# Transposed input and a second bank for the G products in a fused cross-attention and feed-forward kernel

## The chip, the cores and the metric

The kernel runs on one core of a Trainium2 chip. The metric is the device time of one execution in microseconds. A profiled execution is compared with unprofiled ones: its span is the time from its first to its last instruction, and its own time is a little longer. PE is TensorE (matrix products and transposes), PEld its weight loads, ACT is ScalarE, DVE is VectorE, POOL is GpSimd, SP starts the DMAs.

## The reference

64 batches, each with 128 tokens of 128 numbers and 77 context rows of 96 numbers; 16 heads of 64:

```python
def _layernorm(x, axis=-1, eps=1e-05):
    m = jnp.mean(x, axis=axis, keepdims=True)
    v = jnp.var(x, axis=axis, keepdims=True)
    return (x - m) / jnp.sqrt(v + eps)
...
        sim = jnp.einsum('bhid,bhjd->bhij', q, k) * SCALE
        attn = jax.nn.softmax(sim, axis=-1)
        out = jnp.einsum('bhij,bhjd->bhid', attn, v)
        out = out.transpose(0, 2, 1, 3).reshape(B, Nq, INNER_DIM)
        return out @ Wo + bo
...
            scale = 127.0 / jnp.clip(jnp.max(jnp.abs(x), axis=-1, keepdims=True), 1e-05)
            xq = jnp.clip(jnp.round(x * scale), -128.0, 127.0) / scale
...
        gate = jax.nn.silu(_bitlinear(x, w_gate))
        up = _bitlinear(x, w_up)
        return _bitlinear(gate * up, w_down)
    x = x + _L0_xattn_ref(_layernorm(x, axis=-1), ctx_768, ...)
    x = x + _L0_ffn_ref(_layernorm(x, axis=-1), L0_ffn_w_gate, L0_ffn_w_up, L0_ffn_w_down)
```

`_bitlinear` rounds its input to 8 bits by row and its weights to -1, 0 or 1 times their mean magnitude; the hidden width is 512.

## The kernel before

The four attention matrices are folded into two per head: A = Wk Wq^T (96x128) and Wv Wo (96x128). So the scores are LN(x) times G, with G = A^T ctx, and the output is probabilities times V' with V' = ctx Wv Wo. Every such product is made of three single-pass products on numbers split in a leading part (`hi`) and a rest (`lo`). Where a tile is split, ScalarE writes `hi` and VectorE or GpSimd subtracts.

The work is a software pipeline over steps i = 0 to 67 (`steps`). In step i the kernel does, all in one instruction stream per engine, written out by hand: the scores of batch i (`make_scores`, nine products in three banks of PSUM, the accumulator memory of TensorE), its maximum, shift, exponential and sums; for batch i-1 the transposes of the probabilities (`transpose_p`), the projection on V' (`project`) and `add_y`; for batch i-2 the second normalisation, the 8-bit rounding and the gate and up products; for i-3 the silu and the hidden rounding; for i-4 the transposes of the hidden rows (`transpose_h`), the down product and `add_down`. Besides, each step makes a quarter of G for the next group of four batches (`make_next_g(0)` to `(3)`) and two or three fills of V' (`make_v`): two in even steps, three in odd ones. V' goes through DRAM (`store_v`, `load_v`). k is the place of a batch in its group of four.

There are eight banks: three for scores (where y, the transposed x and the normalised second x also sit), one for G (`g_ps`), one for V' and three `free_ps` for the transposed probabilities, gate and up; `free_ps[2]` holds the transposed hidden rows and the down product. A G product is read twice by ScalarE (lines 495 and 519: `g_hi`, then the full copy) before the next may be written; GpSimd makes `g_lo` from the copies (L413).

For x, the kernel before loads token rows (`x_in`), VectorE takes mean and variance (`stats_pair`, at k = 1 and 2), GpSimd subtracts the mean (L375) and scales (L382) for four batches at once, TensorE transposes one batch a step (`transpose_next_x`, L913), ScalarE writes `xt_hi` (L486) and VectorE `xt_lo` (L650); the next scores wait for that. The order of every engine is the order of the calls at the end of its `step`; semaphores join them, and an engine that waits holds up all that stands behind.

Nothing but a hand-written order and these waits decides what runs when:

```python
                make_next_g(2)
                transpose_x2()
                transpose_next_x()
                make_v(*fills[1]) if fills else None
                make_down()
                make_gate()
                make_next_g(3)
                make_up()
```

## Time and profile before

| | us |
|---|---|
| median of 3 runs | 691.05 (690.58 to 691.52) |
| the profiled execution, its own time | 689.52 |
| its span | 687.7 |
| PE busy | 652.4 (95%) |
| DVE busy | 619.8 (90%) |
| ACT busy | 553.8 (81%) |
| POOL busy | 509.2 (74%) |

Busy time counts the whole duration of every instruction, though one begins before the last has ended. The time that a product takes from its neighbours is the distance between starts; the chain of waits shows that. In the rows below a 128x128 product or transpose in f32 stands as two records (x20 for ten products).

### The profile page before, as it was taken

How to read it: one execution, taken by the hardware profiler on the slowest of the kernel's cores; microseconds unless marked ns; L12 is line 12 of the kernel's file. 1: busy time of each engine (PE TensorE's matmuls, PEld its weight loads, DVE VectorE, ACT ScalarE, POOL GpSimd, SP SyncE). 2: the span in 40 equal slices, each digit the busy share in tenths (PEclk: the TensorE clock that was granted, in tenths of full speed). 3: DMA queues.
4: the chain of work that ended last, by engine and by line, in shares of the span. 5: the costliest groups of instructions: out<-in, count | busy, mean ns of one | idle time of the engine just before them, and what ended most of it. 6: DMA issues, size and time to landing. Idle time of an engine off the chain costs nothing.

```text
span 687.7 us, 14930 instructions
## 1 busy us (share of the span) xinstructions
PE 652.4 (95%) x4539; PEld 565.7 (82%) x4602; DVE 619.8 (90%) x1697; ACT 553.8 (81%) x1322; POOL 509.2 (74%) x794
## 2 busy tenths in 40 slices
PE   8799999999999999999999999999999999999873
PEld 7588888888888888888888888888888888888652
DVE  4858999999989999998989999898999989899995
ACT  5768888888988888898888889888888988888653
POOL 3268787788778778878877887887797788778440
PEclk9989999999999999999999999999999999999996
DMA  6365656555465644656555554655456575455410
GB/s 202 107 164 136 155 133 159 130 141 161 107 172 134 153 132 123 159 129 172 133 145 130 136 159 123 178 135 142 129 129 158 127 184 133 113 136 142 137 53 15
DMA packets 169998, 94.68 MB, mean 138 GB/s; under 512 B 5568, under 2 KB 165184, under 8 KB 169920
## 3 DMA queue, kind: packets, MB, share of 16 engines
q1 hardware_dynamic: 169920, 93.73, 52.9%
q8 instruction: 38, 0.62, 0.4%
q14 instruction: 40, 0.33, 0.2%
HBM read 49.14 MB, written 44.56 MB: 136 GB/s over the span
## 4 chain that ended last, share of the span: by engine, by line
PE 48%; DVE 21%; POOL 18%; issue 7%; ACT 4%; DMA 1%; DVEq 0%; another core or an unknown queue 0%; SPq 0%; POOLq 0%; ACTq 0%
PE score_ps L1040 11%; POOL prob L420 8%; POOL g_lo L413 6%; PE free_ps L1024 6%; DVE prob L777 4%; PE score_ps L1066 4%; PE score_ps L1062 3%; PE g_ps L918 3%; PE score_ps L1063 3%; DVE rowsum L781 3%; PE v_ps L990 3%; PE g_ps L920 3%; PE g_ps L919 3%; PE v_ps L991 2%; PE v_ps L992 2%
## 5 line engine op out<-in xcount | busy, mean ns | idle before, releaser
L413 POOL TENSOR_TENSOR g_lo<-g_full,g_hi 128x308 fp32r<-128x308 f32 x240 | 195.6, 815 | 74.2 <-ACT g_full L519 73.2
L420 POOL TENSOR_TENSOR prob<-prob,rowrcp 128x924 f32<-128x924 f32 (+1 forms) x128 | 160.2, 1252 | 6.5 <-DVE rowrcp L786 6.4
L1040 PE MATMUL score_ps<-vp,prob_t 128*128 128x128 f32 (+1 forms) x1280 | 153.7, 275 | 1.6 <-DVE prob L777 1.6
L1040 PEld LDWEIGHTS score_ps<-vp,prob_t 128*128 128x128 f32 (+1 forms) x1280 | 147.9, 192 | 2.4 <-DVE prob L777 2.4
L495 ACT ACTIVATE g_hi<-g_ps 128x308 fp32r<-128x308 f32 x244 | 106.9, 438 | 11.2 <-PE g_ps L920 5.4
L770 DVE TENSOR_REDUCE rowmax<-score_ps 128x12 f32<-128x924 f32 (+1 forms) x128 | 96.0, 791 | 14.6 <-PE score_ps L1066 14.5
L562 ACT ACTIVATE ht<-free_ps 128x512 bf16<-128x512 bf16 x64 | 38.2, 597 | 85.3 <-PE free_ps L1087 85.3
L519 ACT ACTIVATE g_full<-g_ps 128x308 f32<-128x308 f32 x240 | 106.2, 442 | 0.0
L781 DVE TENSOR_REDUCE rowsum<-prob 128x12 f32<-128x924 f32 (+1 forms) x128 | 95.3, 785 | 11.7 <-ACT prob L547 11.6
L777 DVE TENSOR_TENSOR prob<-score_ps,rowmax 128x924 f32<-128x924 f32 (+1 forms) x128 | 100.7, 788 | 0.0
L918 PE MATMUL g_ps<-ctx_hi,at_hi 96*128 96x308 f32 x244 | 96.0, 393 | 4.9 <-ACT g_full L519 3.8
L527 ACT ACTIVATE vst<-v_ps 122x512 f32<-122x512 f32 (+1 forms) x151 | 94.8, 628 | 5.7 <-PE v_ps L992 5.5
L511 ACT ACTIVATE prob_t<-free_ps 128x512 f32<-128x512 f32 (+1 forms) x192 | 95.9, 534 | 3.4 <-PE free_ps L1024 3.0
L547 ACT ACTIVATE prob<-prob 128x924 f32<-128x924 f32 (+1 forms) x128 | 96.0, 750 | 1.3 <-DVE prob L777 1.0
L1024 PE MATMUL free_ps<-ident,prob 128*128 128x128 f32 (+1 forms) x640 | 94.3, 278 | 2.7 <-ACT prob_t L511 1.4
L1024 PEld LDWEIGHTS free_ps<-ident,prob 128*128 128x128 f32 (+1 forms) x640 | 69.9, 139 | 19.1 <-issue 5.9
L1062 PE MATMUL score_ps<-g_hi,xt_hi 128*128 128x462 f32 (+1 forms) x192 | 72.0, 375 | 6.4 <-DVE xt_lo L650 6.2
L990 PE MATMUL v_ps<-wp_hi,ctx_hi 96*122 96x512 f32 (+1 forms) x151 | 74.4, 493 | 0.1
L919 PE MATMUL g_ps<-ctx_lo,at_hi 96*128 96x308 f32 x244 | 74.4, 305 | 0.0
L920 PE MATMUL g_ps<-ctx_hi,at_lo 96*128 96x308 f32 x244 | 73.9, 303 | 0.0
L1066 PE MATMUL score_ps<-g_lo,xt_hi 128*128 128x462 f32 (+1 forms) x192 | 68.7, 358 | 1.5
L1063 PE MATMUL score_ps<-g_hi,xt_lo 128*128 128x462 f32 (+1 forms) x192 | 67.1, 350 | 0.0
(117 smaller groups left out, 1432.2 us busy)
## 6 DMA issues: line engine op xcount, KB each, us to landing
vp<-vp_dram SPq DMA_DIRECT2D x64, 576.0 KB, 5.2
vp_dram<-vst SPq DMA_DIRECT2D x64, 308.0 KB
vp_dram<-vst SPq DMA_DIRECT2D x32, 256.0 KB
vp_dram<-vst SPq DMA_DIRECT2D x32, 180.0 KB
x_in<-x_dram SPq DMA_DIRECT2D x16, 256.0 KB, 4.9
vp_dram<-vst SPq DMA_DIRECT2D x32, 128.0 KB
out_dram<-out_sb SPq DMA_DIRECT2D x16, 256.0 KB, 4.8
vp<-vp_dram SPq DMA_DIRECT2D x64, 40.0 KB, 5.1
```

The source lines that it names most:

```text
L413: pool.tensor_tensor(lo, g_full[:, n % 2, :].rearrange("p (b k) -> p b k", b=GROUP), hi.bitcast(F32), ALU.subtract).then_inc(g_split, 1)
L420: pool.tensor_tensor(part, part, rowrcp[:, j % 2, h0:h1].unsqueeze(2) .broadcast_to([128, h1 - h0, KEYS]), ALU.mult).then_inc(p_ready, 1)
L495: act.activation(g_hi[:, p, :, h * KEYS:(h + 1) * KEYS], bank_[:, 0:GCOLS] .rearrange("p (b k) -> p b k", b=GROUP), ACT.Copy).then_inc(g_h ...
L519: act.activation(g_full[:, n % 2, :], g_ps[:, 0:GCOLS], ACT.Copy).then_inc(g_copied, 1)
L547: act.activation(part, part, ACT.Exp).then_inc(exp_done, 1)
L770: dve.tensor_reduce(out=mx, in_=ps, axis=AX.X, op=ALU.max).then_inc(max_done, 1)
L777: dve.tensor_tensor(pr, ps, mx_b, ALU.subtract).then_inc(s_shifted, 1)
L781: dve.tensor_reduce(out=rowsum[:, q, h0:h1], in_=prob[:, q, h0:h1, :], axis=AX.X, op=ALU.add).then_inc(sum_done, 1)
L918: pe.matmul(out, at_hi[:, h, :], hi, start=True, stop=False)
L1024: last = pe.transpose(PT_BANK[n][0:P_ROWS[c], (c - c0) * TOKENS:(c - c0 + 1) * TOKENS], prob[:, 1 - q, :, :].rearrange("p h k -> p (h k)") ...
L1040: last = pe.matmul(y_ps, prob_t[0:P_ROWS[c], c, :], vp[0:P_ROWS[c], s, c, :], start=(c == 0), stop=(c == P_CHUNKS - 1))
L1066: last = pe.matmul(out, xt_hi[:, q, :], lo, start=False, stop=True)
```

## The change

x is also passed in as [128 dims, 64, 128 tokens], and DMA brings four batches of it at a time. ScalarE and GpSimd split it once per group. It isn't normalised: subtracting the mean of x over its 128 dims is the same as taking the mean over dims out of A, so Wq is centred once at the start (`center_wq`), and the division by the deviation becomes the per-token scale of the exponential. The variance is still computed; the maximum is taken of the unscaled scores. The transpose of x, its two copies a step and the two GpSimd passes are gone. The transposed hidden rows move to the second half of `free_ps[0]`, the down product to the third score bank, and `free_ps[2]` is a second bank for G, used in turn. The order of the calls is new on all engines, the first step's too; early V' fills use fewer banks. The products over 96 context dims are the same in number and shape.

```diff
-FIRST_FILLS = ((0, 8), (8, 12), (12, 15))
-
-FIRST_BANKS = (3, 0, 2, 3, 0, 2, 3, 0, 2, 3, 2, 3, 2, 3, 2)
+FIRST_FILLS = ((0, 7), (7, 12), (12, 15))
+
+FIRST_BANKS = (3, 0, 1, 3)
...
+def more_fills(i):
+
+    fills = fills_at(i)
+    return (fills[:-3], fills[-3:]) if i == 0 else (fills[3:], fills[:3])
+
...
-        ht_ps, down_ps = free_ps[2], free_ps[2][:, 0:DIM]
...
-        y_ps, x2t_ps, xnt_ps = (score_ps[:, n, 0:TOKENS] for n in range(3))
...
+        ht_ps = free_ps[0][:, :].bitcast(BF16)[:, HIDDEN:2 * HIDDEN]
...
+        y_ps, x2t_ps, down_ps = (score_ps[:, n, 0:TOKENS] for n in range(3))
         x2n = score_ps[:, 2, S_HEADS[2] * KEYS:S_HEADS[2] * KEYS + DIM]
+        G_BANK = (g_ps, free_ps[2])
...
+
+            def load_xt(g):
+                sp.dma_start(xt_in[:, :, :], xt_d[:, bass.ds(g * GROUP, GROUP), :]).then_inc(xt_loaded, 16)
...
-                if runs(i) and i >= 1:
+                if k == 0 and next_group(i):
+                    sp.wait_ge(xt_split, g + 1)
+                    load_xt(g + 1)
+                if runs(i) and load_at(i, j) is None:
                     load_v(i, j, turn)
...
-            def norm_center(g, p):
-                pool.wait_ge(mv1_done, g * GROUP + GROUP)
-                pool.tensor_tensor(xn[:, p, :, :], x_in[:, p, :, :],
-                                   mv1[:, p, :, 0:1].broadcast_to([128, GROUP, DIM]), ALU.subtract)\
-                    .then_inc(xc_done, 1)
-
-            def norm_scale(g, p):
-                pool.wait_ge(rstd1_done, g + 1)
-                pool.wait_ge(xc_done, g + 1)
-                pool.tensor_tensor(xn[:, p, :, :], xn[:, p, :, :],
-                                   rstd1[:, p, :].unsqueeze(2).broadcast_to([128, GROUP, DIM]), ALU.mult)\
-                    .then_inc(xn_done, 1)
+            def xt_rest(g, p):
+                pool.wait_ge(xt_hi_done, g + 1)
+                pool.tensor_tensor(xt_lo[:, p, :, :], xt_in[:, :, :], xt_hi[:, p, :, :].bitcast(F32),
+                                   ALU.subtract).then_inc(xt_split, 1)
...
@@ -450,28 +459,26 @@
                             pool.wait_ge(down_added, b - 1)
                         pool.tensor_tensor(ddeq[:, q:q + 1], wdeq[:, 2:3], hstep[:, q:q + 1], ALU.mult)\
                             .then_inc(ddeq_done, 1)
+                split_next_g(0)
                 second_rstd()
-                split_next_g(0)
-                second_scales()
                 split_next_g(1)
-                hidden_scale()
-                split_next_g(2)
-                probabilities(0, 0, 12)
-                split_next_g(3)
-                probabilities(1, 12, HEADS)
                 if next_group(i):
                     if k == 0:
                         norm_rstd(g + 1, 1 - p)
-                    elif k == 1:
-                        norm_center(g + 1, 1 - p)
                     elif k == 2:
-                        norm_scale(g + 1, 1 - p)
+                        xt_rest(g + 1, 1 - p)
                         if next_group(i + GROUP):
                             ctx_lo_part(g + 2, p)
                     elif k == 3:
                         if i >= GROUP:
                             pool.wait_ge(y_added, i - 3)
                         add_bias(1 - p)
+                split_next_g(2)
+                hidden_scale()
+                second_scales()
+                split_next_g(3)
+                probabilities(0, 0, 12)
+                probabilities(1, 12, HEADS)
...
-            def xt_lead(b, use, q):
-                act.wait_ge(xnt_ready, b + 1)
-                act.activation(xt_hi[:, q, :], use, ACT.Copy).then_inc(xt_hi_done, 1)
+            def xt_lead(g, p):
+                act.wait_ge(xt_loaded, (g + 1) * 16)
+                act.activation(xt_hi[:, p, :, :], xt_in[:, :, :], ACT.Copy).then_inc(xt_hi_done, 1)
...
                 def exp_scores(n, h0, h1):
                     if runs(i):
                         act.wait_ge(s_shifted, i * 2 + n + 1)
+                        act.wait_ge(rstd1_done, g + 1)
                         part = prob[:, q, h0:h1, :]
-                        act.activation(part, part, ACT.Exp).then_inc(exp_done, 1)
+                        act.activation(part, part, ACT.Exp, scale=rstd1[:, p, k:k + 1]).then_inc(exp_done, 1)
...
-                        act.activation(ht[:, :], ht_ps[:, :].bitcast(BF16)[:, 0:HIDDEN], ACT.Copy)\
+                        if runs(i - 1):
+                            act.wait_ge(pt_ready, i * 3)
+                        act.activation(ht[:, :], ht_ps, ACT.Copy)\
                             .then_inc(ht_copied, 1)
...
     # ScalarE, end of step
                 copy_next_g(0)
-                copy_early(4)
+                copy_next_g(1)
+                copy_v(*fills[0]) if fills else None
                 copy_pt(0)
                 copy_pt(1)
-                copy_next_g(1)
+                copy_next_g(2)
                 copy_pt(2)
                 exp_scores(0, 0, 12)
-                copy_v(*fills[0]) if fills else None
+                copy_ht()
+                copy_v(*fills[1]) if fills else None
+                copy_x2t()
                 exp_scores(1, 12, HEADS)
+                copy_next_g(3)
                 if i == 0:
                     whole_weights()
-                copy_next_g(2)
-                copy_x2t()
-                if has_next(i):
-                    xt_lead(i + 1, xnt_ps, 1 - q)
-                copy_v(*fills[1]) if fills else None
+                copy_v(*fills[2]) if len(fills) > 2 else None
+                if k == 1 and next_group(i):
+                    xt_lead(g + 1, 1 - p)
+                if i == 1:
+                    copy_extra(0)
+                if i == 1:
+                    copy_extra(1)
                 gate_tanh()
-                copy_next_g(3)
                 whole_h()
-                ctx_ahead()
-                copy_v(*fills[2]) if len(fills) > 2 else None
...
     # VectorE
-            def split_xt(b, use, q):
-                dve.wait_ge(xt_hi_done, b + 1)
-                dve.tensor_tensor(xt_lo[:, q, :], use, xt_hi[:, q, :].bitcast(F32), ALU.subtract).then_inc(xt_split, 1)
+            def center_wq(half):
+
+                hs = slice(half * HC, (half + 1) * HC)
+                dve.wait_ge(wq_loaded[half], 16)
+                dve.tensor_reduce(out=wq_sum[:, hs], in_=wq_raw[:, hs, :], axis=AX.X, op=ALU.add).then_inc(wq_summed, 1)
+                dve.wait_ge(wq_summed, half + 1)
+                dve.scalar_tensor_tensor(wq_raw[:, hs, :], wq_sum[:, hs].unsqueeze(2).broadcast_to([128, HC, DIM]),
+                                         -1.0 / DIM, wq_raw[:, hs, :], ALU.mult, ALU.add).then_inc(wq_centered, 1)
...
-                if i == 0:
-                    stats_pair(1, 1, 1, 2)
+                add_y()
+                if scores:
+                    s_reciprocal(0, 0, 12)
+                add_down()
                 if scores:
                     s_sum(1, 12, HEADS)
-                if scores:
-                    s_reciprocal(0, 0, 12)
                 if hidden:
                     h_round()
-                add_y()
-                if has_next(i):
-                    split_xt(i + 1, xnt_ps, 1 - q)
                 if scores:
                     s_reciprocal(1, 12, HEADS)
-                add_down()
 
...
     # TensorE
-                pe.wait_ge(wq_loaded[c0 // 2], 16)
+                pe.wait_ge(wq_centered, c0 // 2 + 1)
...
-                        if i * GH + n >= 1:
-                            pe.wait_ge(g_copied, i * GH + n)
+                        if i * GH + n >= 2:
+                            pe.wait_ge(g_copied, i * GH + n - 1)
...
-                        make_g(g_ps, 1 - p, k * GH + n)
+                        make_g(G_BANK[n % 2], 1 - p, k * GH + n)
...
-                        pe.wait_ge(xt_split, i + 1)
+                        pe.wait_ge(xt_split, g + 1)
...
+                        if runs(i - 5):
+                            pe.wait_ge(down_added, i - 4)
...
+                        if runs(i - 2):
+                            pe.wait_ge(x2r_done, i - 1)
+                        if runs(i):
+                            pe.wait_ge(s_shifted, i * 2 + 2)
+                        elif i >= 5:
+                            pe.wait_ge(down_added, i - 4)
...
-                        if not runs(i - 1):
+                        if runs(i - 1):
+                            pe.wait_ge(pt_copied, i * 3)
+                        else:
                             pe.wait_ge(gate_used, i - 2)
+                        if runs(i - 4):
+                            pe.wait_ge(ht_copied, i - 3)
...
+                if i < 2:
+                    make_scores()
...
+                make_next_g(0)
...
+                if i > 1:
+                    make_scores()
+                make_next_g(1)
                 make_v(*fills[0]) if fills else None
+                make_next_g(2)
                 transpose_p(0)
                 transpose_p(1)
-                make_next_g(1)
+                make_v(*fills[1]) if fills else None
                 transpose_p(2)
                 project()
-                make_next_g(2)
                 transpose_x2()
-                transpose_next_x()
-                make_v(*fills[1]) if fills else None
+                make_next_g(3)
+                make_v(*fills[2]) if len(fills) > 2 else None
                 make_down()
                 make_gate()
-                make_next_g(3)
+                if i == 1:
+                    make_extra(0)
...
-                make_v(*fills[2]) if len(fills) > 2 else None
```

On VectorE, the calls of a step from the maximum on are now `s_max(0)`, `h_max`, `s_shift(0)`, `h_step`, `s_max(1)`, `x2_norm`, `h_scale`, `x2_max`, `s_shift(1)`, `x2_step`, `x2_scale`, statistics (k = 1, 2), `x2_round`, `s_sum(0)`, and then as in the diff.

TensorE, middle to end of a step in the steady stretch, before (x2r is the rounded second x, ht the hidden rows, x2t its transpose, vp and prob_t the projection):

```order
L1076 MATMUL score_ps<-ident,x2r 128x128
L913 MATMUL score_ps<-ident,xn 128x128
L990 MATMUL v_ps<-wp_hi,ctx_hi 128x512
L991 MATMUL v_ps<-wp_lo,ctx_hi 128x512
L992 MATMUL v_ps<-wp_hi,ctx_lo 128x512
L1095 MATMUL free_ps2<-tern,ht 128x128 x4
L1114 MATMUL free_ps0<-tern,x2t 128x512
L918 MATMUL g_ps<-ctx_hi,at_hi 128x308
L919 MATMUL g_ps<-ctx_lo,at_hi 128x308
L920 MATMUL g_ps<-ctx_hi,at_lo 128x308
L1123 MATMUL free_ps1<-tern,x2t 128x512
```

The same place after:

```order
L1106 MATMUL score_ps<-ident,x2r 128x128
L936 MATMUL free_ps2<-ctx_hi,at_hi 128x308
L937 MATMUL free_ps2<-ctx_lo,at_hi 128x308
L938 MATMUL free_ps2<-ctx_hi,at_lo 128x308
L1118 MATMUL score_ps<-tern,ht 128x128 x4
L1133 MATMUL free_ps0<-tern,x2t 128x512
L1144 MATMUL free_ps1<-tern,x2t 128x512
```

The x transpose has gone, the third quarter of G stands ahead of the transposed probabilities instead, and down, gate and up stand together at the end, each with its own bank.

GpSimd, end of a step, before:

```order
L413 TENSOR_TENSOR g_lo<-g_full,g_hi 128x4x77
L451 TENSOR_TENSOR ddeq<-wdeq,hstep 128x1
L413 TENSOR_TENSOR g_lo<-g_full,g_hi 128x4x77
L420 TENSOR_TENSOR prob<-prob,rowrcp 128x924
L413 TENSOR_TENSOR g_lo<-g_full,g_hi 128x4x77
L420 TENSOR_TENSOR prob<-prob,rowrcp 128x308
L368 TENSOR_TENSOR rstd1<-mv1,eps 128x4
```

After:

```order
L448 TENSOR_TENSOR fdeq<-wdeq,xstep 128x2
L451 TENSOR_TENSOR hdeq<-fdeq 128x1
L422 TENSOR_TENSOR g_lo<-g_full,g_hi 128x4x77
L429 TENSOR_TENSOR prob<-prob,rowrcp 128x924
L429 TENSOR_TENSOR prob<-prob,rowrcp 128x308
```

The large multiplication of the probabilities stood between the third and the fourth `g_lo`; now it stands behind all four.

VectorE, from the row sums of one step to the first maximum of the next, before:

```order
L781 TENSOR_REDUCE rowsum<-prob 128x12
L781 TENSOR_REDUCE rowsum<-prob 128x4
L786 RECIPROCAL rowrcp<-rowsum 128x12
L719 TENSOR_SCALAR hbuf<-hbuf,hscale 128x512
L799 TENSOR_TENSOR x1<-score_ps,xb 128x128
L650 TENSOR_TENSOR xt_lo<-score_ps,xt_hi 128x128
L786 RECIPROCAL rowrcp<-rowsum 128x4
L810 SCALAR_TENSOR_TENSOR out_sb<-free_ps2,ddeq,x1 128x128
L723 BN_STATS bst2<-x1 128x6
L692 SCALAR_TENSOR_TENSOR hbuf<-hbuf,free_ps0 128x512
L728 BN_AGGR mv2<-bst2 128x2
L698 SCALAR_TENSOR_TENSOR hbuf<-free_ps1,hdeq,hbuf 128x512
```

After:

```order
L804 TENSOR_REDUCE rowsum<-prob 128x12
L822 TENSOR_TENSOR x1<-score_ps,xb 128x128
L809 RECIPROCAL rowrcp<-rowsum 128x12
L833 SCALAR_TENSOR_TENSOR out_sb<-score_ps,ddeq,x1 128x128
L804 TENSOR_REDUCE rowsum<-prob 128x4
L742 TENSOR_SCALAR hbuf<-hbuf,hscale 128x512
L809 RECIPROCAL rowrcp<-rowsum 128x4
L746 BN_STATS bst2<-x1 128x6
L715 SCALAR_TENSOR_TENSOR hbuf<-hbuf,free_ps0 128x512
L751 BN_AGGR mv2<-bst2 128x2
L721 SCALAR_TENSOR_TENSOR hbuf<-free_ps1,hdeq,hbuf 128x512
```

`xt_lo` has gone, and the addition of the down product (L833, L810 before) stands ahead of the second row sum and the hidden rounding.

## Rows read from the trace of the kernel before

**Rows 1.** Page, parts 1 and 4: busy time by engine, chain that ended last.
```profile
PE 652.4 (95%) x4539; PEld 565.7 (82%) x4602; DVE 619.8 (90%) x1697; ACT 553.8 (81%) x1322; POOL 509.2 (74%) x794
...
PE 48%; DVE 21%; POOL 18%; issue 7%; ACT 4%; DMA 1%; DVEq 0%; another core or an unknown queue 0%; SPq 0%; POOLq 0%; ACTq 0%
```

**Rows 2.** Starts of the score products: start us, us, engine, line, operation, tiles.
```profile
20.48 0.45 PE L1062 MATMUL score_ps<-g_hi,xt_hi 128*128 128x462 f32 x1
...
36.30 0.59 PE L1062 MATMUL score_ps<-g_hi,xt_hi 128*128 128x462 f32 x1
...
308.98 0.38 PE L1062 MATMUL score_ps<-g_hi,xt_hi 128*128 128x462 f32 x1
...
339.24 0.45 PE L1062 MATMUL score_ps<-g_hi,xt_hi 128*128 128x462 f32 x1 [0.49 <-DVE xt_lo L650]
...
349.39 0.38 PE L1062 MATMUL score_ps<-g_hi,xt_hi 128*128 128x462 f32 x1
...
638.86 0.47 PE L1062 MATMUL score_ps<-g_hi,xt_hi 128*128 128x462 f32 x1 [0.21 <-DVE xt_lo L650]
...
656.70 0.47 PE L1062 MATMUL score_ps<-g_hi,xt_hi 128*128 128x462 f32 x1 [0.90 <-DVE xt_lo L650]
```

**Rows 3.** Windows: us, then busy (instructions) by engine, PEclk, DMA, GB/s.
```profile
34.00:38.00 4.00, 3.91 (x11) 3.40 (x12) 0.60 (x4) 2.04 (x6) 3.88 (x5) 0.50 0.70 204
...
300.00:381.00 81.00, 79.70 (x560) 69.66 (x567) 75.93 (x209) 68.42 (x167) 65.37 (x101) 1.00 0.56 143
```

**Rows 4.** Waits of the whole span: us in total, times, longest us.
```profile
PEld score_ps L1062 <- DVE xt_lo L650: 11.5, 16, 1.4
...
PE score_ps L1076 <- DVE x2r L753: 5.4, 14, 2.7
...
PEld score_ps L1066 <- POOL g_lo L413: 5.3, 15, 0.4
...
POOL g_lo L413 <- ACT g_full L519: 73.2, 66, 5.4
```

**Rows 5.** Chain of waits, one three-product step: start us, us of the chain, what.
```profile
342.56 0.88 PE free_ps L1024 x8
...
344.12 2.23 PE score_ps L1040 x20
...
346.79 0.11 PE score_ps L1076
...
346.90 0.11 PE score_ps L913
...
347.01 0.23 PE v_ps L990
```

**Rows 6.** Groups by line: busy us, mean ns of one, idle before.
```profile
L913 PE MATMUL score_ps<-ident,xn 128*128 128x128 f32 x63 | 17.4, 276 | 0.0
...
L650 DVE TENSOR_TENSOR xt_lo<-score_ps,xt_hi 128x128 fp32r<-128x128 f32 x63 | 17.5, 278 | 0.1
...
L703 DVE TENSOR_REDUCE hmax<-hbuf 128x1 f32<-128x512 f32 x64 | 43.2, 675 | 0.1
...
L375 POOL TENSOR_TENSOR xn<-x_in,mv 128x512 f32<-128x512 f32 x16 | 16.7, 1043 | 0.0
```

**Rows 7.** Groups of ScalarE, different shapes apart.
```profile
L511 ACT ACTIVATE prob_t<-free_ps 128x512 f32<-128x512 f32 x128 | 69.5, 595 | 3.2 <-PE free_ps L1024 3.0
...
L547 ACT ACTIVATE prob<-prob 128x924 f32<-128x924 f32 x64 | 64.2, 1003 | 0.3
...
L577 ACT ACTIVATE hbuf<-free_ps,fdeq 128x512 f32<-128x512 f32 x64 | 45.4, 709 | 2.3 <-remote 1.8 <-PE free_ps L1114 0.5
```

**Rows 8.** Timeline of GpSimd, end of one step.
```profile
308.29 1.74 POOL L420 TENSOR_TENSOR prob<-prob,rowrcp 128x924 f32<-128x924 f32 x1
...
309.98 0.80 POOL L413 TENSOR_TENSOR g_lo<-g_full,g_hi 128x308 fp32r<-128x308 f32 x1
...
310.72 0.72 POOL L420 TENSOR_TENSOR prob<-prob,rowrcp 128x308 f32<-128x308 f32 x1
```

244 lines of the change are left out of this document (123 added, 121 removed).

## The prediction

> **What bounds the kernel now.** I read the page first. TensorE is busy for 95% of the span and VectorE for 90%, and the chain that ended last runs over PE for 48%, DVE for 21% and POOL for 18% [rows 1]. So TensorE leads, but others hold it up now and then. In the middle its clock is the full 2.4 GHz, and VectorE is busy for 75.93 of 81 us [rows 3].
>
> Then I read where each step starts. From scores(0) at 20.48 to scores(1) at 36.30 are 15.8 us; scores(1) to the scores at 638.86 are 60 steps in 602.6 us, 10.04 each; after that two steps take 17.84, 8.92 each [rows 2]. In the steady stretch four steps (308.98 to 349.39) take 40.4 us, and the last of them, 339.24 to 349.39, a three-product step, takes 10.15 [rows 2]. The chain of waits of that step is unbroken on TensorE [rows 5]; I take 10.15 as work alone. A V' product costs 3 x 0.23 = 0.69 [rows 5], so a two-product step holds 9.46 of work, and a group of four 2 x 10.15 + 2 x 9.46 = 39.2. The group takes 40.4 here and 15 groups average 602.6/15 = 40.2: about 1.0 us per group is waiting. The waits name it: for `xt_lo` before the scores (11.5 us in 16 times), for x2r before its transpose (5.4 in 14), for the last `g_lo` at a new group (5.3 in 15) [rows 4]. Together 22 us, about one of each per group; they overlap with running products, which is why 22/15 = 1.5 is more than 1.0.
>
> **The transpose of x (term 1).** 63 stand in the loop with a mean of 276 ns [rows 6], which summed up gives 17.4 us. But what TensorE gets back is the distance between starts: in the chain the transposes of x2 and x take 0.11 us each [rows 5]. So 4 x 0.11 = 0.44 us per group. The Trainium skill (Trace Analysis, Identifying the Most-Contended Engine) says that matmul busy time is no measure of headroom because matmuls are pipelined, and points to the weight loads; the trace agrees, with 276 ns against 0.11 us for the same instruction. Taken by busy time the term would be 17.4 us in all instead of 6.6.
>
> **Seams (term 2).** f32 transposes now change over to split products less often, since down, gate and up stand together. Eight of the transposes of the probabilities take 0.88 in the chain, 0.11 each like the lone ones [rows 5], so a seam costs little. I put 0.04 a step, 0.16 a group; bounds 0 and 0.1 a step.
>
> **The waits (term 3).** `xt_lo` is gone from the end of the step: it is made for four batches two steps ahead. The wait for x2r is eased: the second maximum and shift don't stand ahead of it in the same way, and `xt_lo` (278 ns, [rows 6], about 0.2 between starts) leaves VectorE. The `g_lo` of a new group must now be done by the third score bank of the next step, with one G product between. What is late next are three things. First, `add_down` must be done before the next scores; between down and scores stand gate, up and one quarter of G on TensorE. A 512-wide product takes 0.23 [rows 5], a quarter of G by its width 0.69 x 308/512 = 0.42, together 0.88 us, against some 0.5 for the addition. It fits if VectorE is there on time. Second, the first row sum follows the exponential, which on ScalarE follows the last copy of the transposed probabilities. By widths, TensorE has 1.66 us of scores, two quarters of G (0.84), two V' products (1.38), ten transposes (1.10) and the hidden ones (0.2) up to there, 5.2 to 5.3 after the start of the scores; a copy of some 0.4 and the exponential's 1.00 [rows 7] bring the row sum to 6.8 or 6.9. VectorE, from its place in the step before, can be there at about the same time without statistics and some 0.6 later with them. Third, POOL, below. Of 1.0 us I count 0.65 as recovered; bounds 0.2 and 1.0.
>
> **ScalarE and GpSimd.** Per batch ScalarE loses a copy 128 wide and per group gains one of 512, by the nearest row 595 ns [rows 7], not on the path, since ScalarE is idle for 12 of 81 us [rows 3]. The exponential takes its scale from a tile now. The trace has one such function over a bank: tanh, 709 ns, against 595 for a copy of the same size from the same banks [rows 7]. So at most 0.11 each, two per step, 14 us of ScalarE's time in all; I take 0.08 and nothing on the path, as its cover is that idle time; if both were on the path of every step it would be 60 x 0.16 = 10 us. The Trainium skill (ScalarE: Activation LUTs, What ACT_TABLE_LOAD costs) says that each per-partition pointer operand adds about 93 ns; by that rule the same worst case would be 11 us, and the 114 ns between the two rows go well with it. GpSimd loses two passes over 512 columns a group, 1.04 us each [rows 6], and gains one of the same size. DMA moves another 256 KB a group; the engines are 56% busy [rows 3], so I put 0.
>
> **Sum in the steady stretch.** 0.44 + 0.16 + 0.65 = 1.25 us a group, x 15 = 19 us.
>
> **The start (term 4).** VectorE sums and subtracts for each half of Wq before the first product. No such rows stand in the trace; the nearest is 675 ns for a 512-wide reduction [rows 6], so 4 x 0.65 = 2.6 us, part of it while the DMA lands. The copies and splits of the first G are more in line on VectorE, and I put scores(0) at 24 instead of 20.5. But then there are fewer V' fills before scores(1), and the wait for their store comes later: in the span before, TensorE fell back to 1.2 GHz for 34 to 38 us [rows 3]. I put scores(1) at 33.3 instead of 36.3: 3 us less; bounds -5 and +3.
>
> **The tail (term 5).** Without G and V' the loop is VectorE's, at 8.92 us a step [rows 2]. It loses `xt_lo`, 0.2, and part of the wait for the scores: 0.3 x 4 steps, plus some 0.3 at the end as the first reciprocal comes before the second sum. 1.5 us less; bounds 0 and 3.
>
> **Total.** 19 + 3 + 1.5 = 23.5, 24 us. From the profiled execution's own 689.5 that is 666; its time is 1.5 below the median of the runs, so against those 667.
>
> **Rivals.**
> *All waits go (R1).* VectorE's 9.4 us a step [rows 3] less 0.2 is 9.2, below TensorE's work of some 9.65 a step, so nothing forces any. Then 0.6 + 1.0 + 0.2 = 1.8 a group, 27 us, with 5 at the start and 2 at the end: 34 us, 657. Against it: VectorE now waits at two fixed places, row sum and down.
> *The waits only change place (R2).* The second G bank frees TensorE of nothing, since its own waits for G copies are small, and the two fixed places cost VectorE 1 us in steps with statistics. Then only terms 1 and 2 are left, 0.6 x 15 = 9, with 1 at the start and 1 at the end: 680. For it speaks that VectorE is at 94% in the middle [rows 3]. This is also the case in which the bank does not do what it is there for.
> *The probabilities come late (R3, slower).* GpSimd used to multiply the first 12 heads (1.74 us) before the fourth `g_lo` (0.80), and the last ones (0.72) after it [rows 8]. Now all of it stands behind the fourth `g_lo`, whose copy on ScalarE stands behind the x2 copy and the second exponential. I count, from the start of the scores: 5.3 as above, 2.23 for the projection [rows 5], 0.11 and 0.42 for the x2 transpose and the fourth G quarter, 8.1. The second exponential (by its width a third of 1.00 or a little more) and two copies of 308 columns (by width of the 595 ns some 0.35 each) end at 9.2, `g_lo` at 10.0, the probabilities at 12.4. TensorE wants them 3.2 us into the next step (1.66 + 0.84 + 0.69), that is at 12.5 after a two-product step and 13.2 after a three-product one. There is 0.1 and 0.8 us to spare. From 0.9 us later than I count, the loss of 29.5 x (L - 0.1) + 29.5 x (L - 0.8) eats up the gain; at L = 1.1 it is 38 us against 24, 705. For it: `g_lo` already waits 73.2 us for that copy [rows 4]. Against it: the count comes out even, and the 1.0 us for xt_lo stands earlier in the step.
>
> **How the numbers follow.** Forecast (655.5 to 675) 0.62, R1 0.12, R2 0.19, R3 0.07. R1's 657 and R2's 680 are the centres of cases that meet the forecast's at its ends. The range 653 to 683 takes in most of R1 and R2, and the bounds of terms 2 to 5. A difference of 0.2%, 1.4 us, is about what a measurement of this kernel can tell. Faster: 0.62 + 0.12 + nearly all of 0.19, 0.92. Within 0.2%: 0.02, the far end of R2. Slower: 0.06, R3.
>
> **What the profile after would show.** Right: four steps take 39.0 us (38.6 if R1, 39.6 if R2); no PE wait for `xt_lo`; wait for x2r under 2 us; the transposes of the probabilities don't wait for POOL by more than 0.2 us; scores(1) at 33; tail steps at 8.6. Wrong: a regular wait ahead of the first probability transposes (R3), or ahead of the scores for `add_down` or the x2 transpose (R2); an exponential of over 1.1 us for 924 columns, or scores(1) past 36.

## The result and the profile after

The kernel after takes 683.94 us (median of 4 runs, 681.06 to 685.46), the kernel before beside it 690.82 (690.51 to 691.52): ratio 0.9904, interval 0.9885 to 0.9924. Timed once more, in another series, it was 684.51 at 0.992 (0.9904 to 0.9937). The change is worth 5 to 7 us, 0.8 to 1.0%. The forecast was 667 with a range of 653 to 683: right in sign, three times too large, and 684 lies outside.

The page of the kernel after, parts 1 and 4; these answer to [rows 1]:

```profile
PE 636.8 (94%) x4538; PEld 557.8 (82%) x4538; DVE 609.7 (90%) x1637; ACT 567.2 (83%) x1274; POOL 495.4 (73%) x778
...
PE 39%; ACT 17%; DVE 16%; POOL 14%; issue 11%; DMA 1%; SPq 0%; DVEq 0%; ACTq 0%
```

TensorE is 16 us less busy, but the span fell by only 8.2 (687.7 to 679.5), in what was the fastest of the four executions (681.06), and the chain runs over ScalarE for 17% instead of 4%. Timeline of the kernel after, starts of the score products (start us, us, engine, line, operation), as in [rows 2], and two late fills of V':

```profile
33.77 0.59 PE L1092 MATMUL score_ps<-g_hi,xt_hi 128*128 128x462 f32 x1
...
44.27 0.50 PE L1004 MATMUL v_ps<-wp_hi,ctx_hi 96*128 96x512 f32 x1 [0.69 <-ACT vst L534]
...
45.92 0.80 PE L1004 MATMUL v_ps<-wp_hi,ctx_hi 96*128 96x512 f32 x1 [0.69 <-ACT vst L534]
...
48.13 0.59 PE L1092 MATMUL score_ps<-g_hi,xt_hi 128*128 128x462 f32 x1
...
67.35 0.38 PE L1092 MATMUL score_ps<-g_hi,xt_hi 128*128 128x462 f32 x1
...
303.30 0.39 PE L1092 MATMUL score_ps<-g_hi,xt_hi 128*128 128x462 f32 x1
...
312.43 0.37 PE L1092 MATMUL score_ps<-g_hi,xt_hi 128*128 128x462 f32 x1
...
322.71 0.37 PE L1092 MATMUL score_ps<-g_hi,xt_hi 128*128 128x462 f32 x1
...
332.30 0.37 PE L1092 MATMUL score_ps<-g_hi,xt_hi 128*128 128x462 f32 x1
...
342.60 0.40 PE L1092 MATMUL score_ps<-g_hi,xt_hi 128*128 128x462 f32 x1
...
626.05 0.45 PE L1092 MATMUL score_ps<-g_hi,xt_hi 128*128 128x462 f32 x1 [0.17 <-DVE out_sb L833]
...
645.76 0.45 PE L1092 MATMUL score_ps<-g_hi,xt_hi 128*128 128x462 f32 x1 [0.18 <-DVE out_sb L833]
```

Rows of the kernel before that were not needed until now, its scores(4) and, behind them, a piece of VectorE and GpSimd:

```profile
66.76 0.38 PE L1062 MATMUL score_ps<-g_hi,xt_hi 128*128 128x462 f32 x1
...
337.56 0.79 POOL L413 TENSOR_TENSOR g_lo<-g_full,g_hi 128x308 fp32r<-128x308 f32 x1 [1.18 <-ACT g_full L519]
338.31 1.92 POOL L420 TENSOR_TENSOR prob<-prob,rowrcp 128x924 f32<-128x924 f32 x1
...
337.68 0.95 DVE L719 TENSOR_SCALAR hbuf<-hbuf,hscale 128x512 f32<-128x512 f32 x1
338.55 0.28 DVE L799 TENSOR_TENSOR x<-score_ps,xb 128x128 f32<-128x128 f32 x1
338.75 0.27 DVE L650 TENSOR_TENSOR xt_lo<-score_ps,xt_hi 128x128 fp32r<-128x128 f32 x1
```

With these and [rows 2] the 8.2 us fall into five stretches:

| from, to | before | after | difference | forecast | after, second trace |
|---|---|---|---|---|---|
| start, scores(1) | 36.30 | 33.77 | -2.5 | -3 | 35.44 |
| scores(1), scores(4) | 30.46 | 33.58 | +3.1 | -1 | 34.36 |
| scores(4), scores(61) | 572.10 | 558.70 | -13.4 | -18 | 558.71 |
| scores(61), scores(63) | 17.84 | 19.71 | +1.9 | -0.6 | 19.72 |
| scores(63), end | 31.0 | 33.7 | +2.7 | -0.9 | 34.6 |

The second trace is that of the other series (684.42 us, span 682.8), nearer the median; it differs from the first at the start and the end only. In the first trace the first step and the middle gain 15.9 us, and the steps behind scores(1) and the last ones give 7.7 of it back; in the second it is 14.3 and 9.4. In the middle the four steps take 9.13, 10.28, 9.59 and 10.30 us, 39.3 instead of 40.4. The 40.4 of [rows 2] is a long group: over the twelve from scores(8) to scores(56) the mean is 40.30 before and 39.33 after, so 1.0 us a group. Waits of the kernel after (us in total, times, longest), answering to [rows 4]:

```profile
POOL g_lo L422 <- ACT g_full L526: 117.1, 80, 5.4
...
PE free_ps L1050 <- POOL prob L429: 12.7, 33, 2.9
...
PE score_ps L1106 <- DVE x2r L776: 6.3, 14, 2.6
```

No wait for `xt_lo` is left; instead TensorE waits 33 times for GpSimd's probabilities, and 14 times for x2r as before. GpSimd itself stands 117 us for the copies of G, where it was 73.2 [rows 4]: its splits start late, and the probabilities stand behind them.

### The profile page after: what moved, and what is told of

It is laid out like the page before. It is cut to its first block, busy times and chain, and to the rows that moved or that the text cites. A ratio compares the mean times of both kernels' runs of the same rounds, so it can differ in the third digit from the quotient of the medians.

```text
span 679.5 us, 15066 instructions
## 1 busy us (share of the span) xinstructions
PE 636.8 (94%) x4538; PEld 557.8 (82%) x4538; DVE 609.7 (90%) x1637; ACT 567.2 (83%) x1274; POOL 495.4 (73%) x778
## 4 chain that ended last, share of the span: by engine, by line
PE 39%; ACT 17%; DVE 16%; POOL 14%; issue 11%; DMA 1%; SPq 0%; DVEq 0%; ACTq 0%
PE score_ps L1068 11%; POOL prob L429 10%; PE free_ps L1050 7%; POOL g_lo L422 4%; ACT prob L555 4%; ACT g_hi L502 3%; PE v_ps L1004 3%; ACT g_full L526 3%; PE v_ps L1006 2%; PE v_ps L1005 2%; ACT prob_t L518 2%; ACT vst L534 2%; DVE hbuf L721 2%; DVE hmax L726 2%; PE score_ps L1092 2%
## 5 line engine op out<-in xcount | busy, mean ns | idle before, releaser
L429 POOL TENSOR_TENSOR prob<-prob,rowrcp 128x924 f32<-128x924 f32 (+1 forms) x128 | 158.3, 1254 | 7.7 <-DVE rowrcp L809 7.7
L804 DVE TENSOR_REDUCE rowsum<-prob 128x12 f32<-128x924 f32 (+1 forms) x128 | 100.7, 786 | 8.3 <-ACT prob L555 8.0
L793 DVE TENSOR_REDUCE rowmax<-score_ps 128x12 f32<-128x924 f32 (+1 forms) x128 | 101.0, 789 | 7.6 <-PE score_ps L1096 7.6
L555 ACT ACTIVATE prob<-prob,rstd 128x924 f32<-128x924 f32 (+1 forms) x128 | 103.1, 806 | 4.0 <-DVE prob L800 4.0
L1050 PE MATMUL free_ps<-ident,prob 128*128 128x128 f32 (+1 forms) x640 | 93.0, 275 | 12.9 <-POOL prob L429 12.7
L800 DVE TENSOR_TENSOR prob<-score_ps,rowmax 128x924 f32<-128x924 f32 (+1 forms) x128 | 101.0, 789 | 0.1
L502 ACT ACTIVATE g_hi<-free_ps 128x308 fp32r<-128x308 f32 x120 | 50.8, 423 | 26.2 <-PE free_ps L938 26.1
L1004 PE MATMUL v_ps<-wp_hi,ctx_hi 96*122 96x512 f32 (+1 forms) x158 | 68.5, 433 | 3.6 <-ACT vst L534 3.6
L1006 PE MATMUL v_ps<-wp_hi,ctx_lo 96*122 96x512 f32 (+1 forms) x158 | 62.8, 398 | 0.0
L1005 PE MATMUL v_ps<-wp_lo,ctx_hi 96*122 96x512 f32 (+1 forms) x158 | 62.8, 397 | 0.0
L502 ACT ACTIVATE g_hi<-g_ps 128x308 fp32r<-128x308 f32 x124 | 53.2, 429 | 4.8 <-PE g_ps L938 4.8
L526 ACT ACTIVATE g_full<-g_ps 128x308 f32<-128x308 f32 x120 | 52.3, 436 | 0.0
L936 PE MATMUL g_ps<-ctx_hi,at_hi 96*128 96x308 f32 x124 | 49.0, 395 | 2.0 <-DVE g_lo L685 2.0
```

What stands on the lines that cost most here:

```text
L429: pool.tensor_tensor(part, part, rowrcp[:, j % 2, h0:h1].unsqueeze(2) .broadcast_to([128, h1 - h0, KEYS]), ALU.mult).then_inc(p_ready, 1)
L502: act.activation(g_hi[:, p, :, h * KEYS:(h + 1) * KEYS], bank_[:, 0:GCOLS] .rearrange("p (b k) -> p b k", b=GROUP), ACT.Copy).then_inc(g_h ...
L555: act.activation(part, part, ACT.Exp, scale=rstd1[:, p, k:k + 1]).then_inc(exp_done, 1)
L793: dve.tensor_reduce(out=mx, in_=ps, axis=AX.X, op=ALU.max).then_inc(max_done, 1)
L800: dve.tensor_tensor(pr, ps, mx_b, ALU.subtract).then_inc(s_shifted, 1)
L804: dve.tensor_reduce(out=rowsum[:, q, h0:h1], in_=prob[:, q, h0:h1, :], axis=AX.X, op=ALU.add).then_inc(sum_done, 1)
```

## The experiments

All are compared with the kernel before, run beside them: 690.32 in the first series, 689.47 in the second, 689.59 in the third, 689.94 in the last.

### Why the last steps grew

Timeline of VectorE, GpSimd and TensorE in the kernel after, in a step of the middle and at the end of step 62:

```profile
312.43 0.48 DVE L742 TENSOR_SCALAR hbuf<-hbuf,hscale 128x512 f32<-128x512 f32 x1
...
312.54 1.01 POOL L422 TENSOR_TENSOR g_lo<-g_full,g_hi 128x308 fp32r<-128x308 f32 x1 [1.68 <-ACT g_full L526]
313.52 2.38 POOL L429 TENSOR_TENSOR prob<-prob,rowrcp 128x924 f32<-128x924 f32 x2
...
316.05 1.06 PE L1050 MATMUL free_ps<-ident,prob 128*128 128x128 f32 x8 [0.22 <-POOL prob L429]
...
645.49 1.74 POOL L429 TENSOR_TENSOR prob<-prob,rowrcp 128x924 f32<-128x924 f32 x1 [1.47 <-DVE rowrcp L809]
...
645.53 0.46 DVE L804 TENSOR_REDUCE rowsum<-prob 128x4 f32<-128x308 f32 x1
645.91 1.60 DVE L742 TENSOR_SCALAR hbuf<-hbuf,hscale 128x512 f32<-128x512 f32 x1
```

The rounding of the hidden values (L742) takes 0.48 us at 312.43 and 1.60 at 645.91, where GpSimd's multiplication of 12 heads (L429) is running. Of its 64 times four are long, those of steps 60 to 63, the last with scores; three short ones follow. The first experiment moves it ahead in those steps only:

```diff
                 add_y()
+                early_round = not next_group(i)
+                if hidden and early_round:
+                    h_round()
                 if scores:
                     s_reciprocal(0, 0, 12)
...
-                if hidden:
+                if hidden and not early_round:
                     h_round()
```

> The changed kernel, with one move in the steps from i = 60 on (63 goes without scores): VectorE rounds the hidden values before the reciprocal of the first twelve heads, not behind the second sum. Theory (two engines hold each other up at the on-chip memory): the rounding takes 1.60 us in the last four steps only because GpSimd's multiplication of 12 heads (1.73 us) runs beside it; moved ahead it is done before that begins, takes its usual 0.48, and the last steps go from 9.85 us to about 8.7; three to four such steps give 3.5 to 5 us, so 679 to 680.5 beside 684 for the changed kernel, 0.983 to 0.985 of the kernel before. Rival 1 (the long rounding is hidden, the tail is long for another reason, the pointer scale of the exponential or the second bank): the rounding shrinks to 0.48, steps stay at 9.6 to 9.9, and the time within 1 us of the changed kernel's. Rival 2 (it waits where it now stands): the hidden values come late, VectorE stands ahead of the reciprocal, and the probabilities go later by that wait; steps over 10 us, 2 to 4 us slower.

Measured: 680.12 us, 0.9858 (0.9841 to 0.9875). The timeline of this version at the same place:

```profile
645.15 0.48 DVE L742 TENSOR_SCALAR hbuf<-hbuf,hscale 128x512 f32<-128x512 f32 x1
...
645.84 1.74 POOL L429 TENSOR_TENSOR prob<-prob,rowrcp 128x924 f32<-128x924 f32 x1 [1.87 <-DVE rowrcp L809]
```

The rounding is at 0.48 and the last steps at 8.86 (637.25 to 646.11) instead of 9.85: the theory holds, both rivals fall. The multiplication began with the same 0.27 us to the next scores as before (645.84 to 646.11; 645.49 to 645.76), so in these steps the later reciprocal cost nothing; only the step from scores(60) to scores(61) grew, from 8.63 to 9.03.

### The wait for x2r

The chain of waits of the kernel after, which ends at such a wait:

```profile
322.37 0.65 ACT xt_hi L493
323.01 0.59 ACT hbuf L587
...
330.17 0.33 DVE x2r L776
...
330.64 0.31 PE score_ps L1106
```

The copy of `xt_hi`, four batches at once, 0.65 us, stands on it, ahead of tanh. The experiment moves it:

```diff
                 copy_next_g(0)
+                if k == 1 and next_group(i):
+                    xt_lead(g + 1, 1 - p)
                 copy_next_g(1)
...
-                if k == 1 and next_group(i):
-                    xt_lead(g + 1, 1 - p)
```

> The changed kernel, with one move on ScalarE in the third step before a group's end (k = 1): the copy of xt_hi stands between the two copies of the next G, not ahead of tanh. Theory: the 0.65 us of that copy stand on the chain that ends at TensorE's wait for x2r in the next step (0.4 to 0.6 us, 14 times), so that wait goes and the steps after k = 1 shrink by 0.3 to 0.5 us: 4 to 7 us less, 677 to 680, 0.981 to 0.985 of the kernel before. Rival 1: the second copy of G now comes 0.65 us later, GpSimd splits it later, its probabilities come later, and TensorE waits at the first transposes of probabilities what it did not wait at x2r: within 1 us of the changed kernel's 684. Rival 2: the wait for x2r goes, but the next step's wait for the probabilities starts sooner and grows by as much: the four steps stay at 39.3 us, the time within 1 us.

Measured: 679.88, 0.9857 (0.9837 to 0.9876), and in its list of waits:

```profile
PE score_ps L1106 <- DVE x2r L776: 2.6, 1, 2.6
```

The regular wait for x2r is gone (1 is left, at the start), that for the probabilities is as it was, and the four steps take 39.04 (303.99 to 343.03). The theory holds.

### The wait for the probabilities

```diff
+                probabilities(0, 0, 12)
                 split_next_g(3)
-                probabilities(0, 0, 12)
```

> The changed kernel, with one exchange on GpSimd: the multiplication of the first 12 heads by their reciprocals stands before the split of the fourth part of the next G, not behind it. Theory: in the steps from k = 1 and from k = 3 TensorE waits 0.4 to 0.45 us at its first transposes of probabilities for a GpSimd that began its multiplication 0.8 to 1.0 us late because the split stood ahead of it; the waits go, 15 x 0.8 = 12 us at most, 8 to 12 with what is late next: 672 to 676, 0.973 to 0.979 of the kernel before. Rival 1: the multiplication begins where VectorE's rounding runs, which stretches from 0.48 to 1.2 to 1.6 us as in the last steps; a part is given back (0.5 us a step where VectorE is late next), and 679 to 684 come out. Rival 2 (those waits are in name only, the order of ScalarE or the exponential decides): the first multiplication is early and TensorE then waits at the second half or at x2r: within 1.5 us of 684.

Measured: 704.14, 1.0195 (1.0178 to 1.0212): 20 us slower than the kernel after, past every theory. Groups of this version, different shapes apart (busy us, mean ns | idle before):

```profile
L742 DVE TENSOR_SCALAR hbuf<-hbuf,hscale 128x512 f32<-128x512 f32 x64 | 77.7, 1214 | 0.0
```

The wait that was aimed at fell from 12.7 to 5.5 us (4 times), but the rounding now lies beside the multiplication in nearly every step, 1214 ns on average: 0.73 x 64 = 47 us more on an engine that was 90% busy. What waits in its place are TensorE's projection, for VectorE's shift (L800), and its transpose of x2r, 11.9 us each. Rival 1 named the cause; its price was too small. That the rounding, and not the order on GpSimd, made the loss is shown by the pair of versions below. Now the rounding early alone, with the copy of `xt_hi` moved, with the early multiplication, and all three. "Rounding early" is `h_round` ahead of `s_reciprocal(0, 0, 12)` in all steps.

> The changed kernel with VectorE's rounding of the hidden values ahead of the reciprocal of the first 12 heads in every step. Theory (the rounding is long only while GpSimd multiplies): it takes 0.48 in all 64 steps; besides, it now fills the 0.5 to 0.9 us in which VectorE waited for the down product, so VectorE's sums and its later work come sooner, and the wait for x2r in the step after k = 1 shrinks too: 0.1 to 0.3 us a group beyond the last steps, 676 to 680. Rival (the reciprocal, now 0.3 to 0.5 us later, sets GpSimd's multiplication and TensorE waits for it): in the two steps of a group in which GpSimd has no split ahead of it the wait grows by 0.3, that is 0.6 us a group, 9 us in all: 687 to 690.

> The last one with the copy of xt_hi between the copies of G as well. Theory: moving the copy took off 0.3 us a group (39.33 to 39.02) because of a shorter wait for x2r; if the rounding's new place takes off the same wait, the two overlap and 38.9 to 39.0 us a group come out, 676 to 678; if they are different waits, 38.6 to 38.8, 673 to 675. Rival: as for the last one, slower by the later multiplication: above 684.

> GpSimd's multiplication ahead of the split of the fourth G, and VectorE's rounding ahead of the reciprocal. Alone the first of these made the kernel 20 us slower, with the rounding at 1214 ns on average (0.48 when nothing is beside it), 0.73 us a step more on VectorE. Theory (that collision is all of the loss): the rounding is back at 0.48, VectorE gets 0.7 us a step back, the four steps are at 38.4 to 38.9 us, since the waits for the multiplication are gone too; 671 to 677. Rival 1 (the order on GpSimd costs something else, as the splits now start late and ScalarE and TensorE wait for them): the rounding is short and the four steps stay above 39.5, over 684. Rival 2 (another VectorE instruction takes its place beside the multiplication and stretches as much): the four steps at 40 or more, with another line's mean above its old one by 0.5 us.

> All three moves: rounding early, multiplication early, copy of xt_hi between the copies of G. Theory: as the last one, and 0.2 to 0.3 us a group less where ScalarE's chain to x2r still ends a wait: 38.1 to 38.6 us a group, 668 to 673. Rival: the unhindered work of TensorE, about 9.84 and 9.14 us in steps with three and two V' products (38.0 us a group), or VectorE's own work is reached first, and the copy's place makes no difference: within 1 us of the last one.

| version | us | ratio | four steps |
|---|---|---|---|
| rounding early | 675.57 | 0.9799 (0.9783 to 0.9815) | 39.01 |
| and `xt_hi` moved | 669.14 | 0.9703 (0.9678 to 0.9728) | 38.49 |
| rounding and multiplication early | 677.11 | 0.9807 (0.9785 to 0.9829) | 39.01 |
| all three | 670.32 | 0.9714 (0.9694 to 0.9733) | 38.54 |

Rounding early came out a little better than its theory, and together with the copy better than either figure named: 39.3 us a group went to 39.0 by each move alone and to 38.5 by both, so they take off different waits. The early rounding isn't free. In the steps behind two-product ones it takes 0.24 and 0.41 us off, but at the end of the step k = 2 it puts `add_down` (L833) later, and the next scores, which need the bank of the down product, begin 0.14 us after it: that step grew from 9.61 to 9.91. With the rounding early:

```profile
332.19 0.28 DVE L833 SCALAR_TENSOR_TENSOR out_sb<-score_ps,ddeq,x 128x128 f32<-128x128 f32 x1
...
332.61 0.45 PE L1092 MATMUL score_ps<-g_hi,xt_hi 128*128 128x462 f32 x1
```

In the kernel after L833 starts at 331.76 and these scores at 332.30. The early multiplication adds nothing once the rounding is early: 0.9807 beside 0.9799, 0.9714 beside 0.9703; 677.11 is the bad end of its theory. But the pair shows what the slow run had lost by: the same order on GpSimd with the rounding out of its way is at 677 instead of 704.

Timeline of GpSimd and TensorE in the version with rounding early and `xt_hi` moved, where all 64 roundings take 0.48 us (30.6 in all):

```profile
308.31 0.79 POOL L422 TENSOR_TENSOR g_lo<-g_full,g_hi 128x308 fp32r<-128x308 f32 x1 [1.85 <-ACT g_full L526]
309.06 2.39 POOL L429 TENSOR_TENSOR prob<-prob,rowrcp 128x924 f32<-128x924 f32 x2
...
311.60 1.06 PE L1050 MATMUL free_ps<-ident,prob 128*128 128x128 f32 x8
```

Beside the rows at 312 us of the kernel after this tells where its wait for the probabilities came from. There the rounding began 0.11 us before the split of G, and the split took 1.01; here nothing lies beside it, and it takes 0.79. The difference is 0.22 us, which is what TensorE then stood idle before 316.05. From start to start its transposes are 0.37 and 0.42 us late in the two steps behind two-product ones (3.62 and 3.67 after the scores began, 3.25 where nothing waits); with the early rounding 0.15 and 0.06 are left. Its total wait for the probabilities is 3.9 us here (4 times), against 12.7 (33 times). The place of the split ahead of the multiplication, which I had taken for the whole cause, is unchanged in this version; it may hold the 0.15 that is left, which is gone in both versions with the multiplication early (3.24), though the time is the same.

### The same move in the kernel before

```diff
-                if scores:
-                    s_reciprocal(0, 0, 12)
                 if hidden:
                     h_round()
+                if scores:
+                    s_reciprocal(0, 0, 12)
```

> The kernel before with one move: VectorE rounds the hidden values before the reciprocal of the first twelve heads. There the rounding takes 0.95 us in every fourth step and 0.41 to 0.44 in the others (mean 527 ns), and GpSimd's multiplication 1.88 to 1.92 where it lies beside it, else 1.73 (mean 1806). Theory: both go back to 0.42 and 1.73, 0.5 us in one step of four on VectorE and 0.1 to 0.2 on GpSimd; the reciprocal is 0.4 later in all four, and GpSimd has a split of G ahead of it in most: from 3 us faster to no change, 687 to 690. Rival: the multiplication comes 0.3 to 0.4 later in every step and TensorE waits for it: 3 to 12 us slower, 693 to 702.

Measured: 693.92, 1.006 (1.0043 to 1.0076), 4 us slower. Its timeline:

```profile
336.97 1.09 DVE L719 TENSOR_SCALAR hbuf<-hbuf,hscale 128x512 f32<-128x512 f32 x1
...
336.99 0.79 POOL L413 TENSOR_TENSOR g_lo<-g_full,g_hi 128x308 fp32r<-128x308 f32 x1 [1.18 <-ACT g_full L519]
338.28 1.74 POOL L420 TENSOR_TENSOR prob<-prob,rowrcp 128x924 f32<-128x924 f32 x1 [0.50 <-DVE rowrcp L786]
```

and a line of its waits:

```profile
PE score_ps L1066 <- POOL g_lo L413: 3.4, 10, 0.4
```

The multiplication is at 1.74, as expected, but here the rounding runs into the split of G: its mean rose from 527 to 659 ns. The time is at the low end of the rival's, and half of its mechanism came: GpSimd now waits 25.3 us for the reciprocal (6.4 before). But TensorE doesn't wait for the probabilities any more than before (1.6 us, once); it waits for `g_lo`, for which no product stood idle before. Both causes, the longer rounding and the later reciprocal, are in this run, and it doesn't part them. So the move as such is worth nothing here; that a place free of GpSimd's passes is what counts is the reading of both kernels together, not shown by this run alone.

### The pointer of the exponential

```diff
-                        act.activation(part, part, ACT.Exp, scale=rstd1[:, p, k:k + 1]).then_inc(exp_done, 1)
+                        act.activation(part, part, ACT.Exp, scale=1.0).then_inc(exp_done, 1)
```

> The changed kernel with the exponential's scale a constant 1.0, not a pointer to the deviation of each token; the division by the deviation is left out. Theory: the pointer is what made the exponential of 924 columns 1.07 us (1.00 before) and that of 308 0.54 (0.50), so both go back, 0.11 us a step; GpSimd's multiplication begins up to 0.07 us sooner in the steps that wait for it: 0 to 3 us faster, 681 to 684. Rival: the exponential stays at 1.07, since something else beside it slows it (the copies of G stand elsewhere), and the time is the same.

> The changed kernel itself, so that the others of this series have it beside them on one chip. 681 to 685.5 us in the four runs so far, 0.990 of the kernel before: 0.989 to 0.992 is expected. If it comes out at 0.985 or less, the first runs were high by chance and the gains of the single moves are smaller than read so far.

Measured: 683.4, 0.9907 (0.989 to 0.9925), beside 684.51 for the kernel after in that series: no difference that can be told. Groups of the version with the constant:

```profile
L555 ACT ACTIVATE prob<-prob 128x924 f32<-128x924 f32 x64 | 62.8, 981 | 3.9 <-DVE prob L800 3.9
L742 DVE TENSOR_SCALAR hbuf<-hbuf,hscale 128x512 f32<-128x512 f32 x64 | 47.4, 741 | 0.0
```

and of the kernel after:

```profile
L555 ACT ACTIVATE prob<-prob,rstd 128x924 f32<-128x924 f32 x64 | 68.4, 1069 | 4.0 <-DVE prob L800 4.0
L742 DVE TENSOR_SCALAR hbuf<-hbuf,hscale 128x512 f32<-128x512 f32 x64 | 35.2, 550 | 0.0
```

The pointer costs 88 ns at 924 columns and 91 at 308 (543 and 452). Without it VectorE and GpSimd stand 0.1 us differently to one another, and 21 more roundings became long (1.05 to 1.10). Groups with one such rounding take 39.01 to 39.08 us, groups with two 39.39 to 39.45, and the kernel after, with none, 39.33: so the pointer is on the path with at least 0.3 us a group (an estimate from these groups), and what ScalarE gained without it went to the collision in every second group.

### What the second bank is worth

```diff
-        G_BANK = (g_ps, free_ps[2])
+        G_BANK = (g_ps, g_ps)
...
-                        if i * GH + n >= 2:
-                            pe.wait_ge(g_copied, i * GH + n - 1)
+                        if i * GH + n >= 1:
+                            pe.wait_ge(g_copied, i * GH + n)
```

> The changed kernel with the second bank of G undone: both parts of four 128-row products of G go to one bank again, each waits for the copy of the one ahead, and the average of the weights has a bank of its own again. Theory: the seams were worth what TensorE's unhindered work fell by beyond the transposes of x, about 0.5 us a group, but the steps wait elsewhere, so part of it comes back as waits that shrink: 0 to 5 us slower than the changed kernel, 684 to 689. Rival (the whole gain of the change is the second bank, the transposes of x were hidden or given back): 690 to 693, no faster than the kernel before. Rival 2 (the second bank costs something, since the products now come earlier and ScalarE's copies of G push its exponentials): 679 to 683.

Measured: 722.99, 1.048 (1.0462 to 1.0497), 39 us over the kernel after and 33 over the one before. No theory came near. Its waits:

```profile
PEld g_ps L936 <- ACT g_full L526: 50.9, 89, 1.1
PE g_ps L936 <- ACT g_full L526: 22.3, 44, 0.9
```

The new order puts quarters of G so close together that a single bank makes TensorE stand for ScalarE's two copies: one V' product, 0.7 us, between the second and third, and in a two-product step only down, gate and up between the fourth and the first of the next, where it stands idle for 0.44 us. The steps with three V' products keep their length (10.24), those with two go from 9.15 and 9.61 to 10.46 and 11.08: 2.7 us a group, 40 in 15. For this order the bank is not an extra but its condition.

The other side of it: the kernel before, old order, one bank, with the handling of x left out from step 1 on (transposes and both copies a step; in the second version GpSimd's two passes as well), so that later scores use the x of the first two batches.

```diff
-                        pe.wait_ge(xt_split, i + 1)
+                        pe.wait_ge(xt_split, min(i + 1, 2))
...
-                    if has_next(i):
+                    if i == 0:
                         pe.wait_ge(s_shifted, i * 2 + 2)
```

> The kernel before, in its own order and with its one bank for G, but from step 1 on without the transpose of x on TensorE and without its two copies a step on ScalarE and VectorE (the scores of later batches use the x of the first two; GpSimd's passes over x stay). Theory (the prediction's terms 1 and 3 as they were sized): 0.44 us a group for the transposes and 0.65 for the waits at xt_lo and behind it, 1.1 x 15.5 = 17 us: 672 to 675. Rival 1 (the waits only change place): the 0.44 alone, 7 us: 682 to 684. Rival 2 (the transpose of x filled a time in which the single bank of G was being copied; without it TensorE stands for ScalarE's copies, and only the second bank of the change turns the transposes into gain): 0 to 4 us gained, 686 to 690, with new waits at the products of G.

> The same, and GpSimd's two passes over x (centring and scaling, 1.04 us each a group) left out after the first group. Theory: those passes begin behind the second multiplication in the steps k = 1 and k = 2 and nothing waits for them but the splits of G of the next step, which have slack: within 1 us of the one above. Rival: they held up the splits of the next step and with them the multiplication: 1 to 1.5 us a group, 10 us faster than the one above.

Measured: 686.19, 0.9948 (0.9932 to 0.9964), and 684.07, 0.9914 (0.9901 to 0.9928). Rival 2's figure came out, 3.8 us, but not its mechanism: the products of G wait 3.2 us, no more than before. What replaced the wait is in the list of waits of the first version:

```profile
PE score_ps L1062 <- DVE x L799: 6.4, 16, 0.9
```

and in that of the kernel before:

```profile
PE score_ps L1062 <- DVE xt_lo L650: 6.2, 15, 0.9
```

The wait kept its place and size and changed its name. The rows at 337 us of the kernel before, shown above, tell why. `add_y` (L799) and `xt_lo` (L650) stand one behind the other on VectorE, 0.20 us apart. Both are late since the rounding ahead of them took 0.95 us instead of 0.42, as GpSimd's split of G was running; the scores waited 0.49. `xt_lo` was merely the last of the row. Twelve of the 15 waits look like this one (0.33 to 0.49 us, behind a rounding of 0.94 to 0.96); the other three stand in steps 61 to 63, where the rounding took 0.42, so the stretch isn't their cause. That the waits go with the stretch is read from the traces; no run took the stretch away in this kernel.

GpSimd's passes, to which the prediction gave no price, are worth 2 us more (the intervals don't overlap): over the twelve groups 40.08 us became 39.94, from scores(4) to scores(61) 2.0 in all. Without any handling of x after its start the old order is at 684.07, where the kernel after is: what the new order and the bank gave in the middle beyond that (39.94 to 39.33), it lost at the start and the end.

### The second step

> The version with the early rounding and the moved copy of xt_hi, and one V' fill moved from the end of step 1 to the end of step 2. Theory: in step 1 the last two fills share one bank with the third, each stands 0.69 us for ScalarE's copy and costs 1.65 us in all (starts 44.60, 46.14, 47.79), while a fill in step 2 costs its own 0.7: step 1 goes from 13.8 to about 12.2, step 2 from 9.6 to 10.3, 1 us gained, 667.5 to 668.5 beside 669. Rival: step 2's extra fill also waits for its bank (1.65), and nothing is gained: within 0.5 us.

The edit is `FIRST_FILLS = ((0, 7), (7, 11), (11, 15))`, with the fourth fill made and copied at i = 1 and at i = 2. Measured: 668.73, 0.9695 (0.968 to 0.971), no difference to 669.14 that can be told. Step 1 took 12.44 us, but step 2 12.34. Timeline of that version:

```profile
51.76 0.41 PE L934 MATMUL g_ps<-ctx_hi,at_hi 96*128 96x308 f32 x1 [1.17 <-ACT g_full L526]
...
58.51 0.49 PE L1002 MATMUL v_ps<-wp_hi,ctx_hi 96*122 96x512 f32 x1 [0.82 <-ACT vst L534]
```

The rival held: the moved fill waits for its bank there as well (0.82), and a product of G now waits 1.17 for its copies. The two steps together took 24.78 us, against 23.48 without the move (13.84 and 9.64). A second bank for late fills was not tried.

## Why the prediction was wrong, step by step

**Term 1, the transposes of x (0.44 a group).** The start-to-start reading of 0.11 us stands for the transpose itself: from the transpose of x2r to the second product of V' are 0.45 us in the kernel before (346.63 to 347.08) and 0.34 in the version without transposes and copies (343.58 to 343.92). But only half of it reached the group: over the twelve groups the kernel before fell from 40.30 to 40.08, the whole kernel by 3.8 us. In this step the 0.11 is lost again behind the down products: the gate product starts at 344.75, 0.06 us after ScalarE's copy of x2t ends (344.41 to 344.69), and 0.36 after the down products, where its weights stood 0.24 behind them before (347.55 and 347.79). The prediction took the 10.15 us of that step as TensorE's work alone; without the transpose it is 10.14.

**Term 2, seams (0.16 a group).** Mis-sized, and not a term of its own. A two-product step without a wait takes 9.13 (303.30 to 312.43), where my 9.46 less terms 1 and 2 is 9.31. With 0.69 for the third product a group holds 2 x 9.13 + 2 x 9.82 = 37.9 us of work, against 38.6 forecast. The new order with two banks gave 0.7 more than I had counted. How much of it is the bank can't be said, as the order doesn't stand without it (39 us).

**Term 3, the waits (0.65 a group): failed.** Against the 39.2 that I had taken for work, work fell by 39.2 - 37.9 = 1.3 us and the group by 1.0, so what is waited rose from 1.1 to 1.4, where I had counted 0.65 less. Three steps of the term were wrong. The first reads "`xt_lo` is gone from the end of the step": I took the releaser's name for the cause, while the traces show a stretched rounding two instructions ahead of it, and without `xt_lo` the same wait stood for `x` (6.4 us for 6.2). The 11.5 us that I weighed it by are the idle time of the weight loads; the products stood idle for 6.2, 0.33 to 0.49 once a group. The second is "the wait for x2r is eased": it went from 5.4 to 6.3 us, 14 times as before, since the copy of `xt_hi`, which I had put off the path, stands ahead of tanh. The third is that the probabilities come in time: TensorE now waits for them twice a group, 0.4 us each, more than half of it because the rounding stretches the split of G. The last of the three waits, for `g_lo` at a new group, did go. That more could be had shows in the version with both moves: 38.5, that is 0.6 of waiting.

**ScalarE: failed.** 1069 ns for the exponential where I expected 1003 + 80: right in size. But "nothing on the path" and, of the copy of four batches, "not on the path, since ScalarE is idle for 12 of 81 us" were wrong: an engine's idle time is no cover where its order puts one instruction ahead of another that is waited for. Moving the copy, 0.65 us, gave 0.3 us a group and 4 us in all, and the pointer holds at least 0.3 a group by the estimate above. The Trainium skill (ScalarE: Activation LUTs, What ACT_TABLE_LOAD costs) puts such an operand at about 93 ns; the runs agree, with 88 and 91.

**Term 4, the start (-3): failed.** Up to scores(4) the two traces stand at +0.6 and +3.0, where -4 was forecast. Scores(0) at 23.39 and scores(1) at 33.77 against 24 and 33.3 look right, but that was one execution. In the ten other traces with the same first step scores(1) starts at 35.1 to 35.7, in the four with the old one at 35.3 to 36.3: some 0.6 us gained by the medians. And the term ended there. The kernel after makes five fills in step 1 instead of four, and in one bank where two took turns; the last two start at 44.27 and 45.92 and take until 47.37, 4.0 us from the end of the third (43.42) for 1.4 of work. The two windows below are step 1 before and then after. In the second TensorE is idle for 1.4 us, and its granted clock is lower:

```profile
36.30:47.08 10.78, 10.77 (x65) 9.51 (x64) 6.07 (x16) 7.44 (x18) 5.67 (x9) 0.92 0.55 134
```

```profile
33.77:48.13 14.36, 12.99 (x70) 11.07 (x69) 6.56 (x17) 10.10 (x22) 8.25 (x9) 0.86 0.44 126
```

(us, busy by engine, clock, DMA.) In the kernel after the clock is 1.00 from 42 to 44 us and 0.50, its lower level of 1.2 GHz, from 46 to 48, behind the two waits of the fills. That step alone grew by 3.6 us, the next two were 0.5 shorter.

**Term 5, the tail (-1.5): failed, wrong sign.** +4.6 us. "The loop is VectorE's" was right, but it holds 8.86 us a step once the rounding is moved, 0.06 less than before, where I had counted 0.3. What failed is that an instruction's duration was carried over from the old order. The new order put the rounding behind the reciprocal that starts GpSimd, so 0.48 became 1.60. With the rounding moved the two stretches of the tail are at 17.72 and 31.8, +0.7 against the kernel before.

**Rivals.** R1 fell. R2 (680) was nearest in figure and in kind, "the waits only change place": of its signs the regular wait for x2r came, and that for `add_down` came with the early rounding, while in the kernel after TensorE waited for probabilities instead. R3's place was right to the step: the wait stands in the steps behind two-product ones. At some 0.4 in two steps of four it costs 12 us, not enough to turn the sign, and its cause was in good part the collision, not the order on GpSimd. The sign, "faster" at 0.92, came out; the range was too narrow: for the tail it had a bound of 0, where +4.6 came in, and for term 4 it ended at scores(1).

**What would show it.** Of the signs named, four steps near 39.0 (39.3, between forecast and R2) and no wait for `xt_lo` came, and scores(1) at 33 in the first trace only; x2r under 2 us, no wait for POOL and tail steps of 8.6 did not. With the two moves, rounding and `xt_hi`, the kernel runs at 669.14, near the forecast of 667, but that is chance: from scores(4) to scores(61) it gained 24.9 us where 18 were forecast, and all the rest lost 3.3 where 5.5 were to be gained.

## What to carry to other kernels

When an order of instructions is rewritten, list for VectorE and GpSimd which instructions stand in more than one duration in the old trace (0.42 and 0.95, 1.73 and 1.92, 0.79 and 1.08), and find what lies beside the long ones: those pairs, not the engines' busy sums, say what a new order costs. Name a wait's cause only after reading the two or three instructions ahead of the releaser; taking away the last one alone moved the wait to the next. Before a small copy is put on an engine with idle time, ask what stands behind it in that engine's order. And a buffer's worth depends on the order written for it: removed from the new order it cost 39 us, while all that the change gave was 7.

## What the runs showed of the hardware

VectorE's rounding (one tensor and a scalar, float32, on-chip memory to on-chip memory, 512 columns) and GpSimd's two-tensor passes hold each other up; the one that begins second is stretched. Rounding second: begun at 645.91, while a multiplication that began at 645.49 was running, it took 1.60 and ended 0.28 after the 1.74 us of that one. Rounding first: the split at 312.54 took 1.01 instead of 0.79 and ended 0.64 after the rounding. At 338.31 a multiplication that began while a rounding (337.68 to 338.63) still ran took 1.92 instead of 1.73. A row sum (L804, 308 columns) beside the same multiplication kept its 0.46, and so did VectorE's passes with an operand in the accumulator memory (L715, 0.66 to 0.69). The Trainium skill (SBUF — State Buffer, SBUF: two separate sides) says that VectorE and GpSimd share a port pair as an exclusive lock for a full instruction; all three pairs agree, with a small overlap: the second ends 0.28 and 0.64 us after the first, where alone it takes 0.48 and 0.79.
